# Attention kernel on 8 cores: the order of values, sums and filler jobs on TensorE is planned anew

**Profile.** One profiled execution on the slowest core, in us unless ns is written; L12 is line 12 of the kernel. 1 busy time (PEld: TensorE's weight loads), 2 busy tenths in 40 slices (PEclk: granted clock), 3 DMA queues, 4 the chain that ended last, 5 costly groups with the idle time before them and its releaser, 6 DMA issues.

```text
span 2074.3 us, 42118 instructions; the slowest of 8 cores (2067.2 to 2074.3 us)
## 1 busy us (share of the span) xinstructions
PE 1882.3 (91%) x12224; PEld 716.0 (35%) x12224; DVE 1679.2 (81%) x1905; ACT 1962.8 (95%) x2137; POOL 34.0 (2%) x67
## 2 busy tenths in 40 slices
PE   4989888889999999999999999999999999999876
PEld 2533333234443333343333333333433333333321
DVE  5968898897678788778777877887878888888787
ACT  4989999999999999999999999999999999999995
POOL 0000001000000000000000000000000000000000
PEclk9999999999999999999999999999999999999998
DMA  8432003300021211001121121210002322333474
GB/s 208 152 77 42 12 1 62 57 4 1 1 45 42 62 60 33 2 1 35 51 72 52 42 62 57 56 52 11 7 1 42 92 82 92 103 102 123 139 236 148
DMA packets 65973, 130.74 MB, mean 63 GB/s; under 512 B 7776, under 2 KB 8800, under 8 KB 65632
## 3 DMA queue, kind: packets, MB, share of 16 engines
q1 hardware_dynamic: 55440, 110.65, 16.9%
q0 software_dynamic: 9744, 17.31, 5.3%
q10 hardware_dynamic: 576, 0.09, 0.0%
HBM read 99.19 MB, written 46.14 MB: 70 GB/s over the span
## 4 chain that ended last, share of the span: by engine, by line
PE 64%; ACT 12%; issue 11%; DVE 10%; DMA 1%; ACTq 0%; DVEq 0%; SPq 0%; POOL 0%; POOLq 0%
PE pS L541 21%; PE pO L556 19%; ACT pbuf L682 12%; PE pF L520 5%; PE pF L488 4%; PE pF L479 4%; PE pF L465 4%; DVE psum_p L837 3%; PE pF L472 3%; DMA slots<-x 1%; DVE qbuf L730 1%; PE pF L500 1%; PE pF L573 1%; PE pS L543 1%; DVE xnt L751 1%
## 5 line engine op out<-in xcount | busy, mean ns | idle before, releaser
L682 ACT ACTIVATE pbuf<-pS 128x1024 f16<-128x1024 f32 x2048 | 1904.5, 1072 | 63.5 <-PE pS L543 54.0
L837 DVE TENSOR_TENSOR psum_p<-psum_p,pbuf 128x2048 f16<-128x2048 f16 x864 | 1056.6, 1223 | 188.4 <-ACT pbuf L682 170.1
L541 PE MATMUL pS<-qbuf,kbuf 64*128 64x512 f16 x1888 | 634.0, 381 | 76.9 <-ACT pbuf L682 38.9
L543 PE MATMUL pS<-qbuf,kbuf 64*128 64x512 f16 x1888 | 641.0, 385 | 0.0
L556 PE MATMUL pO<-pbuf,slots 128*64 128x512 f16 x2048 | 542.2, 386 | 1.7 <-DVE po_copy L825 1.6
L558 PE MATMUL pO<-pbuf,slots 128*64 128x512 f16 x2048 | 542.6, 386 | 0.0
L541 PEld LDWEIGHTS pS<-qbuf,kbuf 64*128 64x128 f16 x1888 | 154.5, 93 | 568.2 <-issue 559.5
L556 PEld LDWEIGHTS pO<-pbuf,slots 128*64 128x64 f16 x2048 | 184.4, 109 | 281.0 <-issue 178.8
L558 PEld LDWEIGHTS pO<-pbuf,slots 128*64 128x64 f16 x2048 | 185.0, 109 | 0.0
L543 PEld LDWEIGHTS pS<-qbuf,kbuf 64*128 64x128 f16 x1888 | 155.4, 93 | 0.0
L520 PE MATMUL pF<-xnt,slots 128*128 128x512 f16 x496 | 126.2, 382 | 22.3 <-DVE xnt L751 16.6
(11 more groups left out here) (80 smaller groups left out, 1089.6 us busy)
## 6 DMA issues: line engine op xcount, KB each, us to landing
part_scr<-xh SPq DMA_DIRECT2D x112, 256.0 KB, 2.2
slots<-x SPq DMA_DIRECT2D x32, 512.0 KB, 4.6
xh<-x SPq DMA_DIRECT2D x64, 256.0 KB, 3.1
xh<-part_scr SPq DMA_DIRECT2D x60, 256.0 KB, 3.1
xnt<-part_scr SPq DMA_DIRECT2D x52, 256.0 KB, 4.1
out<-xnt SPq DMA_DIRECT2D x52, 256.0 KB, 2.6
out<-xh SPq DMA_DIRECT2D x12, 256.0 KB, 2.9
wkb<-wk POOLq DMA_DIRECT2D x8, 256.0 KB, 6.1
```

Source lines behind the costliest of these rows:

```text
L541: te.matmul(b[:, 0:512], k[0:64, kc * 128:(kc + 1) * 128], q[0:64, :], start=True, stop=True)
L543: te.matmul(b[:, 512:1024], k[64:128, kc * 128:(kc + 1) * 128], q[64:128, :], start=True, stop=True, tile_position=(64, 0)).then_inc(s_sc, 1)
L682: sc.activation(pbuf(s)[:, (u % 2) * 1024:(u % 2 + 1) * 1024], ps[sbuf_of(u)], AF.Exp, bias=-LN64, scale=0.125).then_inc(s_ex, 1)
L837: v.tensor_tensor(psb(g), psb(g), pbuf(s), ALU.add).then_inc(s_add, 1)
```

**Starting point.**

- time, median of 3 runs: 2076.54 us (2075.36 to 2076.74)
- profiled execution, its own time: 2075.86 us
- span of its slowest core, core 1: 2074.3 us
- busy, share of the span: TensorE: 91%
- ScalarE: 95%
- VectorE: 81%
- exponentials, L682: 2048, busy 1904.5 us, idle before them 63.5 us
- adds of exponentials, L837: 864, busy 1056.6 us
- chain that ended last, by engine: PE 64%, ACT 12%, issue 11%, DVE 10%

**Reference program.**

```python
xn = layernorm(x)                                 # x: (8, 4096, 1024) f32
q, k, v = (xn @ W.T + b, split into 16 heads of 64)
attn = softmax(q @ k.T / 8) @ v                   # 4096 x 4096 scores a head, not causal
y = real(ifft(fft(xn) @ w))                       # w: 1024 x 1024, complex
out = x + (attn @ Wo.T + bo) + (y + bias)
```

**Change tried.** The plan is made step by step with an ordered list of items for each: values of a tile (v), the sums (z) or slots of a filler job (f). A step now takes up to six tiles of values when enough exponentials are ready, and otherwise filler slots. A job that costs over 4 slots is split over two steps, unless the credit is 9 or more or the step is the first of a group. A step whose filler slots leave 6 of 8 slots also gets up to two tiles of values. The credit is given every step instead of every second one: 3.2 slots in the first quarter, 2.65 in the middle, 3.3 from step 768 on (before: 7.4 and then 6.7 for every two steps). The copy of the output accumulator moves to where the last values of a group stand. VectorE's order of consuming follows the same lists.

```diff
@@ -18,16 +18,18 @@
 NTT = T // 128
 NP = 5
 LN64 = float(np.log(64.0))
-SLOTS_A_PHASE = 6.7
-SLOTS_FIRST = 7.4
+SLOTS_MID = 2.65
+SLOTS_LAST = 3.3
+SLOTS_FIRST = 3.2
+WHOLE = 9.0
+MOST_V = 6
 FEW_ADDED = 14
 NBIG = 24
 BIG_FROM = 124
-Z_SLOTS = 5.0
 OVERDRAW = 2.7
 ONE_PASS = 2
 NROW = 192 - 8 * ONE_PASS
-CHORE_A_PHASE = 1.2
+CHORE_A_STEP = 0.6
 NXH = 6
 AHEAD = 4
 NXT = 7
...
@@ -179,45 +182,85 @@
                     first.append(("K", p + 1, qs))
             if p == 7 and qs >= 1 and d == 4:
                 back += [("OF" if qs - 1 < ONE_PASS else "O2", 8 * (qs - 1) + i) for i in range(8)]
-            mine, here, ended = [], [], []
-            if s >= NST and s % 2 == 0:
-                a_phase = SLOTS_FIRST if s < 256 else SLOTS_A_PHASE
-                credit = min(credit + a_phase, a_phase)
-                time = min(time + CHORE_A_PHASE, 2.0)
+            mine, items = [], []
+            if s >= NST:
+                credit = min(credit + (SLOTS_FIRST if s < 256 else SLOTS_MID if s < 768 else SLOTS_LAST), 11.0)
+                time = min(time + CHORE_A_STEP, 2.0)
             while todo and chore_ready(todo[0], s) and time > 0.0:
                 c = todo.pop(0)
                 time -= 0.7 if c[0] == "W" and c[2] < 6 else 0.42
                 chore_at[c] = s
                 self.chore_ord[c] = len(self.chore_ord)
                 mine.append(c)
-            if s >= NST and d == 2:
+            self.chores.append(mine)
+            self.phases[s] = items
+            if s < NST:
+                continue
+            ready = 2 * s - 3 - done_v
+            edge = 31 - done_v % 32 if done_v % 32 < 31 else 32
+            need = max(0, 2 * s - 7 - done_v)
+            left = 8.0
+            took = False
+            if now is None and d not in (1, 2) and ready < min(MOST_V, edge):
+                pick = next((q for q in (first, back) if q and job_ready(q[0], s)
+                             and self.all_of(q[0]) <= credit + OVERDRAW), None)
+                if pick is not None:
+                    now, at = self._begin(pick.pop(0)), 0
+            if now is not None and not need:
+                kind = self.jobs[now]
+                n = self.n_slots(kind) - at
+                if at == 0 and d and credit < WHOLE and n * self.cost(kind) > 4.0:
+                    n //= 2
+                items += [("f", now, at + i) for i in range(n)]
+                credit -= n * self.cost(kind)
+                left -= n * self.cost(kind)
+                at += n
+                if at == self.n_slots(kind):
+                    self._end(now)
+                    ended_at[kind] = s
+                    now = None
+                took = True
+            n = min(ready, edge, MOST_V)
+            if took:
+                n = min(n, 2) if left >= 6.0 else 0
+            elif d == 2:
+                n = min(n, max(need, 2))
+            for u in range(done_v + 1, done_v + 1 + n):
+                items.append(("v", u))
+                self.valued[u] = s
+            done_v += n
+            left -= n
+            if d == 2:
                 assert now is None
-                credit -= Z_SLOTS if g <= 16 else 2.5
+                credit -= 2.5
                 self.z_at[s] = self._begin(("Z", g - 1))
                 self._end(self.z_at[s])
-            elif s >= NST and (s % 2 == 0 or now is None and p == 7 and not first
-                               and back and back[0][0] == "O2"):
-                if now is None:
-                    pick = next((q for q in (first, back) if q and job_ready(q[0], s)
-                                 and (d or self.all_of(q[0]) <= credit + OVERDRAW)), None)
-                    if pick is not None:
-                        now, at = self._begin(pick.pop(0)), 0
-                if now is not None:
-                    kind = self.jobs[now]
-                    n = self.n_slots(kind) - at
-                    if d and n * self.cost(kind) > credit + OVERDRAW:
-                        n = min(n, (self.n_slots(kind) + 1) // 2)
-                    here = [(now, at + i) for i in range(n)]
+                items.append(("z", self.z_at[s]))
+            elif (now is None and not took and p == 7 and left >= 4.0 and d != 1 and not first
+                  and back and back[0][0] == "O2" and job_ready(back[0], s)):
+                kind = back.pop(0)
+                j = self._begin(kind)
+                self._end(j)
+                ended_at[kind] = s
+                items += [("f", j, i) for i in range(2)]
+                credit -= 2.0
+            elif now is None and not took and left >= 6.0 and d not in (0, 1, 15):
+                pick = next((q for q in (first, back) if q and job_ready(q[0], s)
+                             and self.all_of(q[0]) <= credit + OVERDRAW), None)
+                if pick is not None:
+                    kind = pick.pop(0)
+                    now = self._begin(kind)
+                    n = self.n_slots(kind)
+                    if n * self.cost(kind) > 4.0:
+                        n //= 2
+                    items += [("f", now, i) for i in range(n)]
                     credit -= n * self.cost(kind)
-                    at += n
+                    at = n
                     if at == self.n_slots(kind):
                         self._end(now)
-                        ended.append(now)
                         ended_at[kind] = s
                         now = None
-            self.chores.append(mine)
-            self.slots.append(here)
-            self.done.append(ended)
+        self.first_left = done_v + 1
         assert not todo
         assert now is None or self.jobs[now][0][0] == "O"
         self.open_at_end = (now, at)
...
@@ -579,13 +622,13 @@
             def step(s):
                 scores(2 * s)
                 scores(2 * s + 1)
-                if s % 2:
-                    for u in range(2 * s - 6, 2 * s - 2):
-                        values(u)
-                elif s in plan.z_at:
-                    sums(plan.z_at[s])
-                for j, i in plan.slots[s]:
-                    filler(j, i)
+                for item in plan.phases[s]:
+                    if item[0] == "v":
+                        values(item[1])
+                    elif item[0] == "z":
+                        sums(item[1])
+                    else:
+                        filler(item[1], item[2])
 
             te.wait_ge(s_id, 16)
             for t in range(NTT):
@@ -627,7 +670,7 @@
             for j in plan.tail:
                 for i in range(at if j == now else 0, plan.n_slots(jobs[j])):
                     filler(j, i)
-            for u in range(2 * NSTEP - 4, 2 * NSTEP):
+            for u in range(plan.first_left, 2 * NSTEP):
                 values(u)
             sums(plan.z_last)
             for j in plan.last:
@@ -873,14 +916,16 @@
                 if t >= 8 and t % 2 == 0:
                     add((t - 8) // 2)
             for s in range(15, NSTEP):
-                for j in plan.done[s]:
-                    if jobs[j][0] == "V" and jobs[j][2] == 0:
-                        v.wait_ge(s_wv, (jobs[j][1] + 1) * 48)
-                    consume(j)
-                if s % NST == 1:
-                    copy_po(s // NST - 1)
-                if s in plan.z_at:
-                    norm(plan.z_at[s])
+                for item in plan.phases[s]:
+                    if item[0] == "v" and item[1] % 32 == 31 and item[1] < 2 * NSTEP - 1:
+                        copy_po(item[1] // 32)
+                    elif item[0] == "z":
+                        norm(item[1])
+                    elif item[0] == "f" and item[2] == plan.n_slots(jobs[item[1]]) - 1:
+                        j = item[1]
+                        if jobs[j][0] == "V" and jobs[j][2] == 0:
+                            v.wait_ge(s_wv, (jobs[j][1] + 1) * 48)
+                        consume(j)
                 add(s)
                 for c in plan.chores[s]:
                     chore(c)
```

More of the change, by code:

```diff
@@ L58, in __init__ @@
         self.head = []
-        self.slots = []
-        self.done = []
+        self.phases = {}
+        self.valued = {}
         self.chores = []
@@ L163, in chore_ready @@
             return all(ended_at.get(k, s) < s for k in need)
+        done_v = 27
         for s in range(NSTEP):
@@ L252, in _build @@
             for i in range(16):
-                assert ended_at[("V", v, i)] < 16 * NST * v + i - 2
+                assert ended_at[("V", v, i)] < self.valued[512 * v + 2 * i]
 def build_nc():
```

**After the run.** The edit cost 3.7% of the run time.

| | before | after |
|---|---|---|
| time, median | 2075.95 us | 2153.33 us |
| ratio, 95% interval | | 1.0371 (1.0351 to 1.0392) |
| span of the profiled core | 2074.3 us (core 1) | 2151.4 us (core 6) |

The kernel became 3.7% slower. In one of the four runs behind the median one die ran at a lower clock (2181.57 us); the ratio leaves it out.

What follows compares the result with a forecast made beforehand. ScalarE's exponentials were taken to set the pace, with its waits for scores to be won: 9 us in the middle plus 4 earlier minus 2 at the end, 11 us in all, giving 2065 us, range 2047 to 2085.

Steps and rivals of the forecast that it cites:

- the transform jobs stay whole and may now follow each other in neighbouring phases, so that the bank waits stay: From 200 to 600 us: whole transform jobs keep their bank waits, so only 4 of ScalarE's 14.7 us waiting come back.
- 4 us gained: From 200 to 600 us: 4 of the 14.7 us that ScalarE waits for scores come back.
- the sum: Whole kernel: 9 us from the middle plus 4 earlier minus 2 at the end, 11 us gained.
- took nothing off: After 1900 us: rows still follow each other in neighbouring phases, so none of ScalarE's 10.8 us waiting comes back; 2 us added.
- the middle's lower pace moves work to the end: At the end: work arrives late; 2 us added for two further values behind the last step and jobs left over.
- 9 us back from the smoother phases: Middle, 600 to 1600 us: half jobs spread phases evenly, so 9 of ScalarE's 15.3 us waiting for scores come back.
- My lengths: Phases with split jobs: two scores and four slots about 1.5 us, six values and two scores about 1.9.
- The strongest way to slower: At the end: ten or more output jobs behind the last exponential, some 12 us on top, no gain early, 2088 us.

**Why the prediction was wrong.**

I had forecast 2065 us, within 2047 to 2085; measured were 2153.33. In what follows a phase is what TensorE does in a step behind its two tiles of scores, and groups are numbered 0 to 63 as in the plan.

**The main cause.** The new plan puts filler jobs into two steps in a row, and all of them share one PSUM bank that VectorE must empty in between. Before, a phase of values lay between any two jobs except the two-slot ones at the end, and that phase gave VectorE time to empty the bank. After, 52 jobs in groups 1 to 15 and 59 in groups 48 to 59 follow another one directly (15 and 11 of them follow the softmax sums, which use the same bank). In groups 48 to 59 TensorE's waits for the bank rose by 43.5 us (4.8 to 48.3) and the stage by 42.9; in groups 1 to 9 they rose by 21.4 (26.8 to 48.2) and the stage by 46.9. Phases too uneven for the score buffers are not the cause in groups 48 to 59, where TensorE waited only 1.6 us for ScalarE. With values of four tiles and whole jobs put back in the first and last quarter alone, which left neighbours only behind the sums there until the two-slot jobs begin, at the same credit of slots, these stages got back 36.2 and 39.1 us and the kernel took 2089.39 us. That variant also placed 24 and 44 slots fewer in the two stages, worth at most 6 and 10 us at 0.23 us a slot, so the handing over is the main cause and the load at most a smaller one. The same is seen at equal load: group 50, with 46 slots, took 29.85 us in the kernel before, 30.28 in that variant and 33.08 in the changed kernel, with five neighbours. For groups 48 to 59 I call the cause shown; for groups 1 to 9 it is shown as the largest part, with others beside it.

**The step that failed: "the transform jobs stay whole and may now follow each other in neighbouring phases, so that the bank waits stay".** I saw the neighbours and priced them at nothing new. A wait before had come from a job two steps after the last; one in the next step has a whole phase less to hide in, and waits for the bank of at most 2.4 us became waits of up to 3.2. Two costs came with it: ScalarE, fed through three score buffers, ran dry (its waits for scores rose from 20.3 to 61.8 us in groups 1 to 9), and TensorE's mean granted clock in that stage fell from 0.99 to 0.96. Instead of 4 us gained, groups 1 to 15 lost 54.8. Several parts of this are known. VectorE's chores ahead in the queue are one: with them cut to an eighth of their columns, so that most of the Fourier matrix is left out, groups 1 to 9 got 13.6 us back. One wait of 6.3 us is no handover: at the end of group 0 VectorE stood 8.63 us for a load (2.55 before) with the accumulator's copy behind it in its queue, and group 1 took 42.95 us instead of 36.26. The 44 slots that groups 1 to 9 took over are worth at most 10 us. Emptying the bank one add earlier gave 1.6 us there, within the spread of cores. How the loss splits among bank, slots and clock stays open, and so do the 7.9 us of groups 10 to 15, of which the variant with four tiles gave back only 2.4, with 53 slots fewer.

**Groups 48 to 59 had no term in the sum at all.** From 1900 us on I looked at two-slot jobs, saw them neighbours already, and took nothing off. The four groups at the end did take the same time as before (131.0 and 131.7 us, with 40 and 38 neighbours, though 40 slots had moved ahead of them). But the twelve groups before them now got neighbours as well. The rule "split over two steps" holds for only a part of their output jobs of six slots. Split, one such job a cycle of three steps uses 2 slots a step; the credit gives 3.3, so it fills to 9, the rule lets the job through whole, and a second one follows in the next step. Each of these waits some 0.7 to 0.8 us, and the stage lost 42.9. With the emptying one add earlier, its waits fell by 5.3 us and the stage by 5.3. I had also written that the middle's lower pace moves work to the end; it moved all 81 slots to groups 1 to 15 instead, and the slots from group 48 on stayed 672.

**The middle: right in kind, wrong in size.** I forecast 9 us back from the smoother phases; groups 16 to 47 gave 19.5. My lengths held where TensorE did not wait: from 1741.72 us on, in the last quarter, a phase with four slots took 1.50 us (1.5 forecast) and the next one, with six tiles, 1.96 (1.9). ScalarE's waits for scores in groups 16 to 47 fell from 14.8 to 5.1 us. The stage had also lost 81 slots (1344 to 1263), and in the variant with four tiles in the outer quarters, whose middle kept 1328, the gain was 6.7 us: most of what exceeded my 9 us is likely work moved out, with the price paid in the first quarter. The split is what carries the gain. With six tiles and whole jobs in the middle, at the same 1263 slots, the stage took 995.7 us instead of 948.9.

**The strongest way to slower that I named did not happen.** It was ten or more output jobs left behind the last exponential. None was left there; the time from the last exponential's start to the end was 17.1 us before and 17.4 after.

The Trainium skill, "Perfetto Trace Analysis", section "Matmuls", advises that independent groups "should rotate through different PSUM banks so the ACT/DVE evacuation of one overlaps the next group's matmuls". The trace agrees as far as one bank goes, 0.7 to 3.2 us of waiting where it is handed over between neighbouring steps; a second filler bank was not tried, so what it would give is not shown.

**What to carry to other kernels.**

Before two jobs that share a buffer are put closer together, price the way round from the trace: end of the last matmul, what stands ahead in the emptying engine's queue, the emptying, the next start; if the work that used to lie between was hiding it, that work was part of the schedule. A plan's rule should be counted out for every kind of job and every pace, not only for the one it was made for: the same split that carried the middle broke down where the credit outran it. And a gain in a stage may be work moved out of it: compare stages by equal load.

**What the runs showed of the hardware that was not expected.**

A pause of TensorE of 3.14 us was followed by 4 us at a granted clock of 0.58, in the middle of an execution with a mean of 0.990, so that a wait on another engine cost TensorE a second time. With the bank emptied and the accumulator copied later on VectorE the granted clock of groups 1 to 9 fell to 0.89 (0.96 in the changed kernel), and the same matmuls kept TensorE busy 292.08 us instead of 265.09.
